# Second attention: residual load in block 9, row maxima turned as 16 columns, output copied by ScalarE and normalised by GpSimd

### Which function is being tuned?

```python
def _L1_attn_ref(hidden_states, Wq, bq, Wk, bk, Wv, bv):
    q = heads(hidden_states @ Wq + bq)
    k = heads(hidden_states @ Wk + bk)
    v = heads(hidden_states @ Wv + bv)
    scores = jnp.einsum('bhqd,bhkd->bhqk', q, k) / NORM
    probs = jax.nn.softmax(scores, axis=-1)
    ctx = jnp.einsum('bhqk,bhkd->bhqd', probs, v)
    return ctx.transpose(0, 2, 1, 3).reshape(B, S, H)
...
x = x + _L0_conv_ref(_gn(x), ...)
t = _to_tokens(x)
t = t + _L1_attn_ref(_ln_t(t), ...)
t = t + _L1_ffn_ref(_ln_t(t), ...)
```

### Which lines change?

The residual load moves from the head of the loop body into block 9 of its first step. The maxima of a half are laid out as 16 adjacent columns, which one transpose turns to 16 partitions of 128; four transfers in place of two bring them into the row. The turned output is copied from the ring by ScalarE to a new buffer, `OB`; VectorE takes the reciprocals from there, and GpSimd the product, for which the stores now wait. VectorE, once the copy is done, frees the ring slot. ScalarE's waits for the ring ahead of its copies of `psO` go.

```diff
--- before.py
+++ after.py
@@ -551,6 +551,7 @@
     NEXT = 5
     AHEAD = NEXT + HALF // PER_BLK
     EARLY = PER_BLK * (BLK - AHEAD)
+    TOKENS = 9
     RING = 2
     BANKS = 3
     ITERS = STEPS // 2
@@ -567,9 +568,10 @@
         PT = sb("probs", [P, 2, GH, 512], F32)
         MX = sb("halfmax", [P, UNITS, 2], F32)
         MC = sb("rowmax", [P, UNITS], F32)
-        MT = sb("rowmaxT", [GH, QH, 512], F16)
+        MT = sb("rowmaxT", [UNITS // QH, QH, P], F16)
         ident = sb("ident", [P, P], F32)
         OT = sb("outT", [P, QH, 512], F32)
+        OB = sb("outTurned", [P, 4 * GH, VW], F32)
         RC = sb("recip", [P, 4 * GH, 1], F32)
         OS = sb("out", [P, QH, 4 * GH, HD], F32)
         psR = ctx.enter_context(nc.psum_tensor(f"{name}_psR", [P, RING, 1024], F32))
@@ -589,11 +591,13 @@
         maxed = sem("maxed")
         otc = sem("otc")
         recips = sem("recips")
+        turned = sem("turned")
+        normed = sem("normed")
         paced = sem("paced")
         stored = [sem(f"stored{i}") for i in range(QH)]
 
         NLOAD = 16 * 2 * 2 * len(TERMS)
-        NROW = 16 * 2
+        NROW = 16 * GH
         SCORES, PVS = GH * BLK + QH, BLK
         assert SCORES % BANKS == 0
 
@@ -643,7 +647,7 @@
 
         def max_of(j):
             qh, t, pair, kh = j // HALF, j % HALF // (2 * PAIRS), j // 2 % PAIRS, j % 2
-            return qh, t, pair, kh, GH * (qh * (KT // QH) + t) + pair
+            return qh, t, pair, kh, UNITS // QH * qh + KT // QH * pair + t
 
         def place(blk, o, end=False):
             return GH * blk + o + (blk > NEXT) + (blk > AHEAD and not end)
@@ -665,37 +669,50 @@
             for part in range(2):
                 load_values(0, 0, part)
 
-            def step(s, u, first):
+            def normalise(steps, qh):
+
+                pool.wait_ge(recips, steps * QH + qh + 1)
+                pool.wait_ge(stored[qh], steps * 16 + 16)
+                nc.gpsimd.tensor_tensor(OS[:, qh, :, :], OB[:, :, 0:HD], RC[:, :, :].to_broadcast([P, 4 * GH, HD]),
+                                        ALU.mult).then_inc(normed, 1)
+
+            def step(s, u, first, last):
                 for blk in range(BLK):
-                    if blk == 0 and not first:
+                    if blk == 0 and not (first or last):
                         pool.wait_ge(scores, s * SCORES + 1)
                         nc.gpsimd.sem_inc(paced, 1)
                         head.load_step(pool, s + 1, A[1 - u], K[1 - u], loaded[1 - u])
-                    if blk in (6, 8):
+                    if blk == 4 and not first:
+                        normalise(s - 1, 1)
+                    if blk == KT + 4:
+                        normalise(s, 0)
+                    if blk in (6, 8) and not last:
                         pool.wait_ge(pvdone, s * PVS + blk + 2)
                         nc.gpsimd.sem_inc(paced, 1)
                         load_values(s + 1, 1 - u, blk // 2 - 3)
 
-            step(0, 0, True)
-            step(1, 1, False)
+            step(0, 0, True, False)
+            step(1, 1, False, False)
             with pool.Fori(1, ITERS - 1) as i:
                 for u in range(2):
-                    step(2 * i + u, u, False)
-            step(STEPS - 2, 0, False)
+                    step(2 * i + u, u, False, False)
+            step(STEPS - 2, 0, False, False)
+            step(STEPS - 1, 1, False, True)
+            normalise(STEPS - 1, 1)
 
         @block.sync
         def _(sp):
             def row_of_maxima(buf, qh, unit):
 
                 sp.wait_ge(exped, unit + 1)
-                for r in range(2):
-                    row = 64 * r + R
-                    sp.dma_start(A[buf][row:row + 1, :, 512 * qh:512 * qh + 512], MT[PAIRS * r:PAIRS * r + PAIRS, qh, :])\
-                      .then_inc(mrow, 16)
-
-            def store(s, qh, base, n):
-
-                sp.wait_ge(ring_free, base + n + RING + 1)
+                for h in range(GH):
+                    row, of = 64 * (h // 2) + R, slice(KT // QH * h, KT // QH * h + KT // QH)
+                    sp.dma_start(A[buf][row:row + 1, h % 2, 512 * qh:512 * qh + 512].rearrange("o (t q) -> o t q", q=P),
+                                 MT[of, qh, :]).then_inc(mrow, 16)
+
+            def store(s, qh):
+
+                sp.wait_ge(normed, s * QH + qh + 1)
                 sp.dma_start(OD[s][:, 4 * qh:4 * qh + 4, :],
                              OS[:, qh, :, :].rearrange("p (t h) d -> p t (h d)", t=4)).then_inc(stored[qh], 16)
 
@@ -712,9 +729,10 @@
             def step(i, u, jobs, base, first, last):
                 s = 2 * i + u
                 more = not (last and u == 1)
-                if u == 0 and not first:
-                    early.tokens(sp, (i - 1) * early.per, ROUNDS * PAIR // P - (ITERS - 2) * early.per if last else early.per)
                 for blk in range(BLK):
+                    if blk == TOKENS and u == 0 and not first:
+                        sp.wait_ge(pvdone, s * PVS + blk + 2)
+                        early.tokens(sp, (i - 1) * early.per, ROUNDS * PAIR // P - (ITERS - 2) * early.per if last else early.per)
                     if blk == NEXT + 1:
                         row_of_maxima(u, 1, s * SCORES + place(NEXT, GH) + 1)
                     if blk == AHEAD + 1 and more:
@@ -729,11 +747,11 @@
                         sp.wait_ge(pvdone, s * PVS + blk + 2)
                         early.attn(sp, OD, blk - 6)
                     if blk == 4 and not (first and u == 0):
-                        store(s - 1, 1, base, number_of(jobs, u, ("back", -1, 1)))
+                        store(s - 1, 1)
                     if blk == KT + 4:
-                        store(s, 0, base, number_of(jobs, u, ("back", 0, 0)))
+                        store(s, 0)
                 if not more:
-                    store(s, 1, base, number_of(jobs, u, ("back", 0, 1)))
+                    store(s, 1)
 
             for u in range(2):
                 step(0, u, JOBS_FIRST, BASE0, True, False)
@@ -778,10 +796,8 @@
                 pe.wait_ge(maxed, combined)
                 if free is not None:
                     pe.wait_ge(exped, free)
-                for t in range(KT // QH):
-                    at = GH * (half * (KT // QH) + t)
-                    mm = nc.tensor.transpose(psS[0:GH, bank(m), P * t:P * t + P], MC[:, at:at + GH], ident[:, :])
-                mm.then_inc(scores, 1)
+                of = slice(UNITS // QH * half, UNITS // QH * half + UNITS // QH)
+                nc.tensor.transpose(psS[0:UNITS // QH, bank(m), 0:P], MC[:, of], ident[:, :]).then_inc(scores, 1)
 
             def pv(s, buf, i, blk, part, end=False):
 
@@ -854,21 +870,25 @@
             head.wait_projected(act)
             nc.scalar.sem_inc(otc, 1)
 
-            def copy_out(s, qh, before):
+            def copy_out(s, qh):
 
                 act.wait_ge(pvdone, s * PVS + KT * (qh + 1) + 2)
-                if before is not None:
-                    act.wait_ge(ring_free, before + RING + 1)
                 nc.scalar.copy(OT[:, qh, :], psO[:, :]).then_inc(otc, 1)
+
+            def copy_turned(half, n, base, shift):
+
+                act.wait_ge(ring_full, base + n + 1)
+                act.wait_ge(normed, half)
+                nc.scalar.copy(OB[:, :, :].rearrange("p x v -> p (x v)"), psR[:, (n + shift) % RING, 0:512]).then_inc(turned, 1)
 
             def row(half, s, m, done):
 
                 act.wait_ge(scores, s * SCORES + m + 2)
                 if done is not None:
                     act.wait_ge(mrow, done)
-                nc.scalar.activation(MT[:, half, :], psS[0:GH, bank(m), :], ACT.Copy, scale=-1.0 / MAXSCALE).then_inc(exped, 1)
-
-            def step(i, u, first, last, before):
+                nc.scalar.activation(MT[:, half, :], psS[0:UNITS // QH, bank(m), 0:P], ACT.Copy, scale=-1.0 / MAXSCALE).then_inc(exped, 1)
+
+            def step(i, u, jobs, base, first, last, shift):
                 s = 2 * i + u
                 end = last and u == 1
                 for blk in range(BLK):
@@ -884,40 +904,25 @@
                     if blk == AHEAD and not end:
                         row(0, s, place(blk, GH), s * (QH * NROW) + 2 * NROW)
                     if blk == 0 and not (first and u == 0):
-                        copy_out(s - 1, 1, before(u - 1, 1))
+                        copy_out(s - 1, 1)
                     if blk == KT:
-                        copy_out(s, 0, before(u, 0))
+                        copy_out(s, 0)
+                    for n, j in jobs[u][blk]:
+                        if j[0] == "back":
+                            copy_turned(s * QH + j[1] * QH + j[2], n, base, shift)
                 if end:
-                    copy_out(s, 1, before(u, 1))
-
...
             row(0, 0, -1, None)
             for u in range(2):
-                step(0, u, True, False, before_first)
-            step_1 = before_in(base_of(1), BASE0, JOBS_FIRST, JOBS)
```

(37 more changed lines are left out.)

### What did one profiled run look like?

How to read it: one execution, slowest core, us unless ns; L and a number is a source line. 1 busy time by engine, 2 the same in 40 slices (tenths; PEclk the granted TensorE clock), 3 DMA queues, 4 the chain that set the end, 5 groups by cost and what they waited for, 6 DMA issues and landing times. The chain is left out here.

```text
span 3184.2 us, 68204 instructions
## 1 busy us (share of the span) xinstructions
PE 2773.9 (87%) x21058; PEld 1094.7 (34%) x21058; DVE 2348.8 (74%) x3662; ACT 1951.7 (61%) x3195; POOL 910.2 (29%) x1426
## 2 busy tenths in 40 slices
PE   5987999999999999996997799999999999982687
PEld 3665122222222222222655122222222222261565
DVE  4553998998999999881544898888889988862222
ACT  2433266676666666664443598888888888930333
POOL 0011333332333333221232111111111111036676
PEclk9777699999999999997899799999999999975899
DMA  6676645544544554442565321111111111152121
GB/s 124 207 239 199 112 98 102 110 101 95 110 99 97 102 109 98 95 97 70 154 182 157 91 79 42 49 48 43 49 48 46 36 48 48 51 134 16 53 65 45
DMA packets 209434, 298.18 MB, mean 94 GB/s; under 512 B 58252, under 2 KB 145174, under 8 KB 204594
## 3 DMA queue, kind: packets, MB, share of 16 engines
q0 software_dynamic: 67200, 170.53, 23.0%
q1 hardware_dynamic: 142004, 124.60, 14.4%
HBM read 186.25 MB, written 109.19 MB: 93 GB/s over the span
## 5 line engine op out<-in xcount | busy, mean ns | idle before, releaser
L458 ACT ACTIVATE a_probs<-a_psS 128x1024 f32<-128x1024 f32 x768 | 744.2, 1021 | 399.5 <-PE a_psS L371 397.3
L931 DVE TENSOR_REDUCE a_halfmax<-a_psR 128x2 f32<-128x1024 f32 x768 | 890.4, 1220 | 96.4 <-PE a_psR L757 95.2
L880 ACT ACTIVATE a_probs<-a_psS 128x512 f32<-128x512 f32 x1536 | 832.3, 596 | 139.5 <-PE a_psS L773 113.6
L503 DVE TENSOR_REDUCE h_halfmax<-a_psR 128x1 f32<-128x512 f32 x768 | 490.1, 685 | 53.2 <-PE a_psR L353 48.7
L503 DVE TENSOR_REDUCE a_halfmax<-a_psR 128x1 f32<-128x512 f32 x768 | 492.6, 685 | 49.4 <-PE a_psR L353 44.9
L796 PE MATMUL a_psO<-a_probs,a_v 128*32 128x256 f32 x6144 | 502.9, 400 | 16.4 <-ACT a_outT L862 15.0
L371 PE MATMUL a_psS<-a_qrows,a_krows 121*128 121x512 f16 x1536 | 404.1, 385 | 45.5 <-DMA a_qrows<-relh 43.2
L382 PE MATMUL a_psO<-a_probs,a_v 128*32 128x512 f32 x3072 | 418.0, 617 | 0.6 <-ACT a_probs L458 0.6
L796 PEld LDWEIGHTS a_psO<-a_probs,a_v 128*32 128x32 f32 x6144 | 122.9, 109 | 311.0 <-ACT a_probs L880 225.0
L1284 PE MATMUL p_psQ<-p_xnT,p_wqk 96*128 96x512 f32 x384 | 188.7, 656 | 16.0 <-DVE p_xnT L1438 13.9
L371 PEld LDWEIGHTS a_psS<-a_qrows,a_krows 121*128 121x128 f16 x1536 | 121.3, 98 | 233.6 <-issue 109.1
(11 more groups left out here) (211 smaller groups left out, 3239.0 us busy)
## 6 DMA issues: line engine op xcount, KB each, us to landing
qk<-p_half SPq DMA_DIRECT2D x96, 256.0 KB, 3.4
a_qrows<-rel POOLq DMA_DIRECT2D x96, 256.0 KB, 4.2
a_v<-v POOLq DMA_DIRECT2D x96, 256.0 KB, 3.0
v<-p_v SPq DMA_DIRECT2D x36, 512.0 KB, 6.2
a_qrows<-qk POOLq DMA_DIRECT2D x144, 128.0 KB, 4.8
relh<-p_rel SPq DMA_DIRECT2D x48, 256.0 KB
attn<-a_out SPq DMA_DIRECT2D x96, 128.0 KB, 1.9
rel<-p_rel SPq DMA_DIRECT2D x36, 256.0 KB
```

What stands on the lines that cost most here:

```text
L458: nc.scalar.activation(PT[:, blk % 2, 2 * pair:2 * pair + 2, :], psS[:, b0:b0 + 2, :], ACT.Exp, scale=scale).then_inc(exped, 1)
L503: nc.vector.tensor_reduce(mx[:, unit, half:half + 1], psR[:, slot, :], AX.X, ALU.max)\
L880: nc.scalar.activation(PT[:, blk % 2, o, :], psS[:, bank(m), :], ACT.Exp, scale=scale)\
L931: nc.vector.tensor_reduce(MX[:, unit:unit + GH - 1:PAIRS, kh], psR[:, slot, :].rearrange("p (r k) -> p r k", r=2), AX.X, ALU.max).then_inc ...
```

### What were the times without the change?

| what | value |
|---|---|
| median of 3 runs | 3177.33 us (3174.06 to 3189.02) |
| profiled execution | 3185.91 us, span 3184.2 us |
| busy share of the span | PE 87%, DVE 74%, ACT 61%, PEld 34%, POOL 29% |
| mean granted TensorE clock | 0.91 |
| stretch from 2000 to 2400 us (second attention) | PE 370.65, DVE 355.44, ACT 334.96, POOL 65.01 us busy of 400; clock 0.95 |

### What happened to the run time?

The kernel needs nearly the same time, 0.34% less.

The changed kernel takes 3175.60 us against 3185.89 us for the kernel before, medians of 20 runs each side by side; the ratio is 0.9966, 95% interval 0.9954 to 0.9977, so about 10 us less (7 to 15). The forecast was 35 us less. It counted from the first three runs of the kernel before (median 3177.33 us), whose median over 20 runs is 8.6 us higher.

The account below looks back on a forecast made before the run. PE, ACT and DVE were taken to follow one another closely in the second attention, ACT's exponentials running nearly back to back; 23 us from turns and 12 us from halves, 35 us off 3177, gave 3142 us, range 3105 to 3174.

Parts of the forecast that it names:

- The gain per half: In the 48 halves of the second attention: 0.25 us won in each, 12 us together.
- The turn of the loop: Second attention's loop end, passed ten times: PE stands 3.88 us, a turn costs 6.6 us; moving the load returns 2.3 us.
- a jump's own cost: At the loop's turn: a jump has its own cost, unsized, so 2.3 us of 6.6 us a turn is taken back.
- Its rival: At the turns the stall is the jump's own, nothing returns; 3192 us; no separate chance, within 0.5% 0.24, slower 0.06.
- The clock behind the turn: After PE's idle time at the turn: granted clock 0.51 for 8.5 us, losing another 2.7 us.
- The key and query loads of GpSimd: Twelve loads that still meet the loop's turn, one reason for taking back 2.3 us a turn and not all.
- The 48 halves: Second attention: perhaps 0.15 us from one transpose for four, about 0.1 us from turning the output; 12 us in all.
- the rival's 0.3 us of delay per half: ACT's added 0.6 us copy, less the shorter row's return, delays 48 halves by 0.3 us each; no separate chance.
- GpSimd has room for the products: In the turning of the output, GpSimd can take over the products from DVE; no cost was set for it.

### Why was the prediction wrong?

It forecast 3142 us, 35 us less. The kernel became 10 us faster (3185.89 to 3175.60 us, ratio 0.9966). The direction and the place were right. The step that failed is the size of what the moved residual load gives back at the turn: 23 us were forecast and 11 us came. The gain per half was about three times too large, a term for the end of the stage was missing, and 8.6 us of the distance from 3142 us lie in the starting point, the median of three runs, 3177.33 us, where 20 runs gave 3185.89 us.

**The turn of the loop: mechanism right, size wrong.** The prediction said that TensorE's stand of 3.9 us at each turn was mostly its instruction fetch behind the 576 KB residual load, and took 2.3 us a turn, 23 us in all, for moving the load. The moved load is the main cause of what was gained: a half with a turn fell from 26.25 to 24.98 us, 11 us over nine turns. With the load alone moved it fell to 24.92 us while the other halves stayed at 20.00 us, and with the load put back at the loop's head the changed kernel was 11 us slower than the kernel before (ratio 1.0033, 1.0013 to 1.0053), its loop branch at 5.57 us. But the load's share of the stand was small: the branch went from 4.70 to 3.83 us, as the first packet of the fetch started 1.16 us into it and not 2.07 us. The other 3.83 us are the fetch of the body itself. With the value matmuls merged, so that TensorE's body had 1,254 instruction records a pass and not 1,766, the instruction queue brought no packet in the loop where it had brought nine a pass, the branch took 0.21 us, and a turn cost nothing. The Trainium skill says that a taken branch whose target page is not in the current window of two pages has to wait for a DMA fetch of that page (Runtime: NRT & Kernel Launch, section "Instruction fetch mechanics"). The traces agree that the branch waits for a fetch, with 3.83 us for it here; they do not bear out two pages for TensorE, as the section counts 256 instructions a page and the bodies of 1,254 and 1,318 records were passed without a packet. The first attention of this kernel is the one with 1,318 records a pass, and with a branch of 0.21 us: two figures of the trace before could have told that the stand outlives the load. The prediction did name a jump's own cost, and gave it too little. Its rival, that the stand is the jump's own and nothing comes back, was nearer for the stand, of which 3.83 of 4.70 us are the fetch alone, and wrong in that nothing comes back. Two readings were wrong beside this: the turn was counted ten times where nine are taken, which made 66 us and 23 us of 59 and 21; and block 9 lies some 30 us behind the turn, not 14 us ahead of the load's old place. Nothing else in the sum hung on the second.

**The clock behind the turn.** The prediction priced the fall of the clock at 2.7 us a turn. The fall remained, as the stand did: the lower level (0.50) was granted for 51 us in all behind the nine turns, in place of 68 us. A turn's half was still 5.16 us over the others (24.98 and 19.82 us), of 6.26 us before. So 82% of the turn's cost was kept; the prediction took back 2.3 us of 6.6 us and so kept 65%.

**The key and query loads of GpSimd.** The prediction held some gain back because they still meet the turn. Released only behind the turn, they left the branch at 3.64 us. They cost nothing at the turn; moved away from it, they came late in two passes and cost some 9 us there.

**The 48 halves: right in kind, a third of the size.** A gain of 0.25 us per half, 12 us, was predicted. The three halves of a pass without a turn gained 0.17 us on average (19.99 to 19.82 us). The shorter turning of the maxima gave 0.08 us in each of them, with the layout alone changed, where 0.15 us was forecast; the transpose took 0.28 us and not 0.15 us. The rest of the change (ScalarE's copy, GpSimd's product, ScalarE's waits for the ring that went) neither gained nor cost anything in two of the three halves and gained 0.27 us in the third, for a reason that was not tested; so the rival's 0.3 us of delay per half did not come. In the steps outside the loop a half gained 0.08 us. In the loop's first pass the halves became longer, from 19.49 to 19.66 us up to 19.61 to 19.85 us. ScalarE's first pass was written out with constant waits before, and is in the loop now. In the kernel before, too, the halves of that pass (19.49 to 19.65 us) were shorter than those of the passes in the loop (19.84 to 20.20 us); that this is the reason was not tested by itself. In all some 4 us came back.

**The end of the attention: a missing term.** The prediction said that GpSimd has room for the products, and asked no further. It has, but not for the last one: GpSimd's DRAIN at the end of the stage takes 8.8 to 8.9 us. In the kernel before it had been over long before the last product; behind GpSimd's own last product it delayed the next stage by 6.3 us (8.50 against 2.24 us). With that one product given back to VectorE the gap was 2.20 us and the kernel's ratio to the kernel before was 0.9945 (0.9924 to 0.9966). The last product, now behind ScalarE's copy, also came 1.7 us later.

The sum with measured terms: 11 us from turns and 4 us from halves, less 6 us for the drain and 2 us for the last output, 8 us, beside 10 us measured.

**What stays open.** With the residual load alone moved, the gain was 5 us (none to 11), less than the 12 us of the profiles (9 x 1.33). With the rest of the change and the load at the head there was a loss of 11 us (4 to 17), where drain, last output and halves account for 4. The load at the head does not disturb both kernels alike. With four row transfers in place of two ahead of it, SyncE issued it 0.5 us ahead of the branch and not 1.3 us; the first packet of the fetch started 2.8 us into the branch and not 2.1 us, and the branch took 5.57 us, and 5.42 us with the layout of the maxima alone changed, against 4.70 us. Over nine turns this is an estimate of some 8 us, from 5.57 less 4.70 us, and would explain the rest of the loss; but the profiled half with a turn was no longer for it (26.30 against 26.25 us), and the kernel before was not profiled on the chips of these two runs. So the exact share of each part is known only to some 5 us.

### What carries over to other kernels?

Before pricing what stands near a loop's turn, count the branches that are taken, find how long the branch takes in another loop of the same program, and see whether the instruction queue moves packets in either: a body that is fetched anew in each pass keeps that cost (here 3.8 us and a slow clock after it, 5 us a turn) whatever transfer is moved away. When an idle engine is given work, look at what it does at the end of the stage, and give the last piece to an engine whose end is cheap: here one product of 0.6 us on GpSimd cost 6 us. An edit that adds transfers to an engine also shifts what that engine issues after them: two more row transfers brought the load 0.8 us nearer to the branch. A shorter body can cost more than it gives when it is bought with a coarser order of matmuls: the merged set removed all turn costs and added 2.85 us to each half.

### What did the runs show of the hardware?

- TensorE's loop branch took 0.21 us with 1,254 and 1,318 instruction records in a pass, with no packets of the instruction queue q8, and 3.3 to 6.3 us with 1,766 to 1,792 records, with 9 packets of 16 KB each pass. ScalarE's and VectorE's branches in the same loops took 0.04 to 0.07 us.
- Where the body was fetched, the branch ended 1.2 to 1.9 us behind the end of the first packet of q8 that started in it (63 turns). Without a load near, that packet started 0.9 to 1.6 us into the branch. With the 576 KB load issued 1.3 us ahead of the branch it started 1.8 to 2.3 us into it (branch 4.70 us on average), and with the load 0.5 us ahead 2.5 to 3.2 us (5.42 and 5.57 us).
- GpSimd's DRAIN at the end of the second attention took 8.82 us where transfers were the last that it had issued, and 8.91 us behind a product.
